# Two tiles per expert at least, expert weight units beside 14 tiles, a turned middle layer and a bank of its own for ranks

### What is the reference?

```python
h = ln(ln(x, pw_g[pathway], pw_b[pathway]), cp_g[comp], cp_b[comp])
t, s = ln(x, tm_g[time], tm_b[time]), ln(x, ms_g[scale], ms_b[scale])
m, n, r = (x + mlp_ln(c)[:, None, :] for c in (memory, noise, resource))
cat = concatenate([w[k] * v for k, v in enumerate((h, t, m, n, r, s))], -1)   # w = softmax(aw)
y = ln(silu(cat @ int_W1 + int_b1) @ int_W2 + int_b2, int_g, int_b)
topw, topi = top_k(softmax(y @ w_gate.T), 2)          # weights divided by their sum
out = x + sum over the two experts e of topw * ((silu(y @ w1[e].T) * (y @ w3[e].T)) @ w2[e].T)
```

### Which lines change?

- An expert has at least two tiles (MIN = 2). So the list of tiles can be up to 46 long (39 before), and the second 128 rows of every region, and the spare rows, are filled with padding early in the token loop.
- 15 units (20 before) are split before the experts; the other 33 (28 before) stand beside the first 14 tiles (7 before). GpSimd splits none; VectorE does all the subtracts.
- A tile's weight and token number are copied into a table, `marks`, with the next tile's preparation, and from there into the two small operands of the output add. The load of a later tile's rows waits for that copy.
- The middle layer is computed with weights as the stationary operand, so that its output comes out turned; the two transposes and the copy after silu fall away.
- The ranks have bank 4 for themselves; logits wait for the tile before's top-two selection and no longer for its slots.
- GpSimd's order in one step near the end of the token loop is the usual one, scatter ahead of root_y.
- The last part of the late weights is loaded after the last logits and no longer after the plan. The plan's tables lie in `cat`.

The core of the diff:

```diff
@@ -30,7 +30,8 @@
-NT = (K * T + K * (P - 1) + (E - K) * P) // P
+MIN = 2
+NT = K * T // P + (E - K) * MIN + K * (MIN - 1)
 ROW = D + 2
@@ -41,9 +42,9 @@
 SHIFT = 2
-SPLIT_A = 11
-SPLIT_B = 20
-BESIDE = E - 1
+SPLIT_A = 9
+SPLIT_B = 15
+BESIDE = MIN * (E - 1)
@@ -385,20 +386,11 @@
-            assert last >= min(E, t.at() + 2) * UNITS
+            assert last >= min(E, (t.at() + 1) // MIN + 1) * UNITS
             return [Unit(u) for u in range(first, last)]
-        def of_pool(u):
-
-            return u.known and u.at() >= SPLIT_B and u.at() % 3 == 2
-
         def wait_unit(engine, u):
-
-            pools = u.at() // 3 - SPLIT_B // 3 + (u.at() % 3 == 2) if u.known and u.at() >= SPLIT_B else 0
-            if of_pool(u):
-                engine.wait_ge(split_lo_p, pools)
-            else:
-                engine.wait_ge(split_lo, u.at(1, 1 - pools))
+            engine.wait_ge(split_lo, u.at(1, 1))
@@ -470,6 +462,15 @@
                 load_tile(t)
+                if t.is_first():
+                    sp.dma_start(pad_rows[:], a["pad_rows"]).then_inc(s_pad, 16)
+                if t.is_first(2) and not t.is_first():
+                    sp.wait_ge(s_pad, 16)
+                    for e in range(E):
+                        row = e * REGION + P
+                        sp.dma_start(routed[row:row + P, :], pad_rows[:]).then_inc(s_second, 16)
+                    sp.dma_start(routed[E * REGION:E * REGION + P, :], pad_rows[:]).then_inc(s_spare, 16)
+                    sp.dma_start(out[T:T + P, :], pad_rows[:, 0:D]).then_inc(s_out0, 16)
                 if t.plus(-2).inside(NTOK):
@@ -480,15 +481,13 @@
                 fill_out(Tile(n // 2, n % 2))
-            sp.dma_start(pad_rows[:], a["pad_rows"]).then_inc(s_pad, 16)
             sp.wait_ge(xn_done, NTOK)
-            sp.wait_ge(s_out0, 16 * NTOK)
+            sp.wait_ge(s_out0, 16 * (NTOK + 1))
             load_late(0)
-            sp.wait_ge(s_pad, 16)
-            sp.dma_start(out[T:T + P, :], pad_rows[:, 0:D]).then_inc(s_out0, 16)
-            sp.dma_start(routed[E * REGION:E * REGION + P, :], pad_rows[:]).then_inc(s_spare, 16)
             sp.wait_ge(out_mm, NTOK)
             load_late(1)
+            sp.wait_ge(logit_mm, NTOK)
+            load_late(2)
             pad_regions(sp, 0, 2)
@@ -499,7 +498,7 @@
                     sp.wait_ge(flip_x, t.at(1, -1))
-                    sp.wait_ge(meta_step, t.at(2, -2))
+                    sp.wait_ge(meta_step, t.at(1, -1))
                     sp.sem_inc(relay_s, 1)
@@ -508,7 +507,6 @@
             load_xs(Tile(0, 1))
-            load_late(2)
             pad_regions(sp, 4, 6)
@@ -603,10 +603,7 @@
             def step(n):
-                works = (2, gather_pw), (1, root_a), (-4, scatter), (-2, root_y), (-3, exp_gap)
-                if isinstance(n.pair, int) and n.at() == NTOK + 1:
-                    works = (-2, root_y), (-4, scatter), (-3, exp_gap)
-                for lag, work in works:
+                for lag, work in ((2, gather_pw), (1, root_a), (-4, scatter), (-2, root_y), (-3, exp_gap)):
                     if n.plus(lag).inside(NTOK):
@@ -628,20 +625,8 @@
-            def rest_of_units(units):
-                for u in units:
-                    if of_pool(u):
-                        pool.wait_ge(split_hi, u.at(1, 1))
-                        nc.gpsimd.tensor_tensor(w_lo[:, bass.ds(u.at(2 * I, I), I)], w_all[:, bass.ds(u.at(I, SHIFT * I), I)],
-                                                w_hi[:, bass.ds(u.at(2 * I), I)], ALU.subtract).then_inc(split_lo_p, 1)
-
-            def expert_step(t):
-                rest_of_units(units_beside(t.plus(1)))
-                add_tile(t)
-
             pool.wait_ge(s_out0, 16 * (NTOK + 1))
-            rest_of_units(units_beside(Tile(0, 0)))
-            pipeline(pool, expert_step, 0, LEAST, BESIDE + 1, 0)
+            pipeline(pool, add_tile, 0, LEAST, 2, 0)
             pool.wait_ge(plan_step, PLAN)
@@ -763,7 +744,7 @@
                             work(n.plus(lag))
-                alive((0, copy_gates), (-2, copy_s1), (-3, affine_y), (2, norm_x))
+                alive((0, copy_gates), (-3, affine_y), (2, norm_x))
                 for u in units_in_step(n):
@@ -823,13 +804,13 @@
             pad_regions(act, 1, 3, 5, 7)
-            for u in units_left[SHIFT:-4]:
+            for u in units_left[SHIFT:-1]:
                 round_unit(u)
...
             round_xs(Tile(0, 0))
-            for u in units_left[-4:]:
+            for u in units_left[-1:]:
                 round_unit(u)
-            pipeline(act, expert_step, 0, LEAST, BESIDE + 1, 0)
+            pipeline(act, expert_step, 0, LEAST, BESIDE + 2, 0)
             tiles_needed(act, tile_count(act), expert_step)
@@ -1158,7 +1138,7 @@
             dve.sem_inc(experts_ready, 1)
-            for u in units_left[:-4]:
+            for u in units_left[:-1]:
                 rest_of_unit(u)
@@ -1182,17 +1162,18 @@
+                nc.vector.tensor_copy(marks[:, bass.ds(t.at(2), 2)], xs[:, t.parity, D:D + 2]).then_inc(meta_step, 1)
+
+            def weigh(t):
+
                 p = t.parity
+                dve.wait_ge(meta_step, t.at(1, 1))
                 if not t.is_first(2):
                     dve.wait_ge(s_add, t.at(16, -16))
-                nc.vector.tensor_copy(tok[p][:], xs[:, p, D + 1:D + 2]).then_inc(meta_step, 1)
-                nc.vector.tensor_copy(weight[:, p:p + 1], xs[:, p, D:D + 1]).then_inc(meta_step, 1)
-
-            def weigh(t):
-
-                p = t.parity
+                nc.vector.tensor_copy(weight[:, p:p + 1], marks[:, bass.ds(t.at(2), 1)]).then_inc(weigh_step, 1)
+                nc.vector.tensor_copy(tok[p][:], marks[:, bass.ds(t.at(2, 1), 1)]).then_inc(weigh_step, 1)
                 dve.wait_ge(d_mm[1], t.at(1, 1))
-                dve.wait_ge(meta_step, t.at(2, 2))
+                dve.wait_ge(weigh_step, t.at(2, 2))
                 nc.vector.tensor_scalar(yo[:, p, :], bank[6][:, 0:D], weight[:, p:p + 1], None, ALU.mult).then_inc(yo_done, 1)
@@ -1205,9 +1186,9 @@
                     rest_of_xs(t.plus(1))
+                    meta(t.plus(1))
                 for u in units[2:3]:
                     rest_of_unit(u)
-                meta(t)
                 hidden(t, 1)
@@ -1315,24 +1295,20 @@
                 pe.wait_ge(s_xt[p], i.pair * 16 + 16)
-                o = bank[3][:, 0:D]
-                mm(o, onehot[0:KR, bass.ds(i.at(P), P)], shifts[:], start=True, stop=False)
-                for f in range(DC):
-                    mm(o, x_t[:, p, f, :], w_x[:, f, :], start=False, stop=False)
-                yield
-                for n, c in enumerate((0, 1, 2, 3, 10, 11)):
-                    last = mm(o, cat[:, p, n, :], w_in[:, c, :], start=False, stop=(n == 5))
-                    if n == 1:
+                for oc in range(DC):
+
+                    o = bank[3][:, oc * P:(oc + 1) * P]
+                    out_cols = slice(oc * P, (oc + 1) * P)
+                    mm(o, shifts[:, out_cols], onehot[0:KR, bass.ds(i.at(P), P)], start=True, stop=False)
+                    for f in range(DC):
+                        mm(o, w_x[:, f, out_cols], x_t[:, p, f, :], start=False, stop=False)
+                    if oc == 0:
+                        yield
+                    for n, c in enumerate((0, 1, 2, 3, 10, 11)):
+                        last = mm(o, w_in[:, c, out_cols], cat[:, p, n, :], start=False, stop=(n == 5))
+                    if oc == 0:
                         yield
                 last.then_inc(in_done, 1)
-
-            def flip_s(i):
-                pe.wait_ge(silu_done, i.at(1, 1))
-                if not i.is_first():
-                    pe.wait_ge(s1t_done, i.at())
-                for f in range(DC):
-                    last = nc.tensor.transpose(bank[4][:, f * P:(f + 1) * P], s1[:, f * P:(f + 1) * P], ident[:])
-                last.then_inc(s1t_mm, 1)
@@ -1358,7 +1334,7 @@
                 if not i.is_first():
-                    pe.wait_ge(slot_step, i.at(SLOTN))
+                    pe.wait_ge(top_step, i.at(TOPN))
                 for f in range(DC):
@@ -1367,15 +1343,17 @@
                 pe.wait_ge(top_step, i.at(TOPN, TOPN))
-                mm(bank[7][:, 0:E], before[:], oh_sum[:, p, :], start=True, stop=False)
-                mm(bank[7][:, 0:E], ones[:], seen[:, p, :], start=False, stop=True).then_inc(rank_mm, 1)
+                if not i.is_first():
+                    pe.wait_ge(slot_step, i.at(SLOTN))
+                mm(bank[4][:, 0:E], before[:], oh_sum[:, p, :], start=True, stop=False)
+                mm(bank[4][:, 0:E], ones[:], seen[:, p, :], start=False, stop=True).then_inc(rank_mm, 1)
             def step(n):
...
                             work(n.plus(lag))
-                alive((0, flip), (-4, rank), (-2, flip_s), (-3, flip_y))
+                alive((0, flip), (-4, rank), (-3, flip_y))
                 inner = integrate(n.plus(-1)) if n.plus(-1).inside(NTOK) else iter(())
```

(39 more changed lines are left out.)

### Where does the old version spend its time?

How to read it: one execution, slowest core, us unless ns; L and a number is a source line. 1 busy time by engine, 2 the same in 40 slices (tenths; PEclk the granted TensorE clock), 3 DMA queues, 4 the chain that set the end, 5 groups by cost and what they waited for, 6 DMA issues and landing times.

```text
span 456.5 us, 10711 instructions
## 1 busy us (share of the span) xinstructions
PE 389.5 (85%) x2496; PEld 270.6 (59%) x2532; DVE 275.8 (60%) x898; ACT 240.3 (53%) x494; POOL 173.7 (38%) x176
## 2 busy tenths in 40 slices
PE   5789989999995157879779999999999999999962
PEld 3367768778874024546446666666666666666541
DVE  2888888778865788878764454544545445443420
ACT  3737666776666087777744453453544535444420
POOL 3535678777555402545532212122121221212121
PEclk9679999999999568999999999999999999999986
DMA  7976677888879642345446656465565655657581
GB/s 256 340 261 185 240 231 262 269 243 274 254 228 332 219 163 54 64 83 96 75 75 115 101 90 117 89 111 105 85 119 93 103 113 84 118 96 96 89 104 14
DMA packets 93971, 69.03 MB, mean 151 GB/s; under 512 B 71032, under 2 KB 88457, under 8 KB 93563
## 3 DMA queue, kind: packets, MB, share of 16 engines
q1 hardware_dynamic: 85338, 55.07, 47.3%
q0 software_dynamic: 8032, 13.15, 15.0%
q10 hardware_dynamic: 576, 0.53, 0.4%
HBM read 39.86 MB, written 12.36 MB: 114 GB/s over the span
## 4 chain that ended last, share of the span: by engine, by line
PE 49%; issue 14%; POOL 11%; DVE 9%; DMA 8%; ACT 5%; SPq 1%; POOLq 1%; DVEq 0%; ACTq 0%
PE bank L1404 15%; PE bank L1402 15%; PE bank L1403 13%; DMA both<-both 5%; POOL routed_rows L585 4%; POOL both L554 2%; POOL q_ L559 2%; PE bank L1411 2%; DVE both L1167 2%; DMA both<-routed_rows 1%; POOL r_y L559 1%; DVE both L1180 1%; POOL pw_idx L551 1%; ACT both L794 1%; PE bank L1282 1%
## 5 line engine op out<-in xcount | busy, mean ns | idle before, releaser
L1402 PE MATMUL bank<-w_all,both 128*128 x576 | 175.1, 310 | 17.4 <-DVE both L1167 7.6
L1404 PE MATMUL bank<-w_all,both 128*128 x576 | 174.7, 310 | 2.0 <-issue 0.2
L1403 PE MATMUL bank<-w_all,both 128*128 x541 | 163.2, 305 | 0.0
L627 POOL DMA_INDIRECT out_rows<-both,tok x36 | 57.7, 1603 | 186.6 <-DVE both L1196 174.3
L1402 PEld LDWEIGHTS bank<-w_all,both 128*128 128x128 f16 x576 | 56.8, 99 | 50.2 <-issue 25.6
L785 ACT CAST both<-both 128x512 f16<-128x512 f32 x72 | 40.7, 565 | 81.0 <-DVE both L1175 64.7
L1180 DVE TENSOR_TENSOR both<-both 128x512 bf16<-128x512 f32 x72 | 50.6, 703 | 48.9 <-ACT both L785 48.9
L1175 DVE TENSOR_TENSOR both<-both,bank 128x512 f32<-128x512 f32 x72 | 44.2, 614 | 56.0 <-PE bank L1404 55.0
L1404 PEld LDWEIGHTS bank<-w_all,both 128*128 128x128 bf16 x576 | 57.0, 99 | 26.9 <-issue 1.3
L1403 PEld LDWEIGHTS bank<-w_all,both 128*128 128x128 f16 x576 | 56.8, 99 | 26.5 <-issue 1.1
L778 ACT ACTIVATE both<-bank 128x512 f32<-128x512 f32 x72 | 38.9, 540 | 45.7 <-PE bank L1404 45.5
(11 more groups left out here) (152 smaller groups left out, 495.3 us busy)
## 6 DMA issues: line engine op xcount, KB each, us to landing
w_all<-in_w_exp SPq DMA_DIRECT2D x16, 1008.0 KB
both<-routed_rows SPq DMA_DIRECT2D x38, 129.0 KB, 2.1
w_all<-in_w_exp SPq DMA_DIRECT2D x2, 2048.0 KB, 9.2
both<-in_x_t SPq DMA_DIRECT2D x16, 128.0 KB
out_rows<-w_all SPq DMA_DIRECT2D x16, 128.0 KB
w_all<-in_x SPq DMA_DIRECT2D x2, 768.0 KB, 11.5
w_all<-in_w_exp SPq DMA_DIRECT2D x1, 1280.0 KB, 7.2
both<-both SPq DMA_TRANSPOSE x72, 3.2
```

What stands on the lines that cost most here:

```text
L627: nc.gpsimd.indirect_dma_start(out, bass.IndirectOffsetOnAxis(ap=tok[t.parity][:, 0:1], axis=0), yo[:, t.parity, :], None, compute_op=ALU. ...
L1402: mm(o, x_hi, w(w_hi, 0), start=first, stop=False)
L1403: mm(o, x_hi, w(w_lo, 1), start=False, stop=False)
L1404: return mm(o, x_lo, w(w_hi, 0), start=False, stop=last)
```

### How fast was the old version?

| what | before |
|---|---|
| time, median of 3 runs (lowest to highest) | 460.72 us (460.51 to 461.07) |
| profiled execution: time, span | 458.31 us, 456.5 us |
| TensorE busy (matmuls) | 389.5 us, 85% |
| VectorE, ScalarE, GpSimd busy | 275.8, 240.3, 173.7 us |
| expert tiles (output adds) | 36 |
| mean of a unit's cast on ScalarE | 0.94 us, x48 |
| mean of a unit's subtract on VectorE, on GpSimd | 1.12 us, x38; 2.13 us, x10 |
| mean of the subtract of a hidden half on VectorE (L1180) | 0.70 us, x72 |

### What was predicted before the run?

The prediction took weight conversion to set the expert stage's pace first and TensorE afterwards. It summed 460.7 - 12 - 3 - 1 = 444.7 us, if no expert has 128 tokens or fewer, and predicted 445 us, range 438 to 459.

### Did it help?

Faster: a run takes 3.0% less time than it did.

| what | before | after |
|---|---|---|
| median (lowest to highest) | 460.62 us (458.73 to 461.07) | 446.43 us (444.72 to 448.39) |
| ratio after to before, 95% interval | | 0.9701 [0.9653, 0.9749] |
| profiled execution: time, span | 458.31, 456.5 us | 448.39, 446.5 us |
| first turn of the 16th token tile (L1299; L1279) | 126.83 | 128.93 |
| last scattered rows landed (157.05 + 3.79; 156.83 + 6.34) | 160.84 | 163.17 |

The kernel is 14.2 us faster by the medians. In the profiled executions, of which the later one is the slowest of its four runs, it is 9.9 us: the experts start 2.4 us later and take 12.4 us less. No expert got an extra tile.

The account below looks back on a forecast made before the run.

Parts of the forecast that it names:

- 12 of those 15 us: Expert stage: spreading 33 units over 14 tiles, about 2.4 a tile instead of 4, saves 12 us of 15 us excess.
- the 2.8 us forecast: Expert stage: after spreading, some 0.2 us of excess was expected to remain in each of 14 tiles.
- The marks let the load of rows go without the output add: Expert stage: the row marks free the load of a tile's rows from the output add; no size given.
- GpSimd's subtract stretches a VectorE one from 0.7 to 2.3 us: Expert tiles with units: beside GpSimd's 2.44 us subtract, a VectorE subtract takes 2.30 us; the page's mean is 0.70.
- The last scatter comes 3 us earlier in spite of the late weights: Drain: scatter ahead of root_y, and ranks not waiting for a bank, bring the last scatter about 3 us earlier.
- The turned layer gains about 1 us, since GpSimd sets the pace: Token loop: two transposes go, but GpSimd sets the pace; 1 us from the last steps, which padding writes may cost again.
- Experts with few tokens might get a second tile: Strongest way to be slower (slower: 0.17): each expert with 128 tokens or fewer gets a padding tile, 7.2 us.
- largest term: Expert stage: the 12 us saving counted for taking GpSimd out and spreading the units over 14 tiles.
- drain term: Drain: the 3 us saving counted for the last scatter coming earlier, in spite of the late weights.

### Why the prediction came out right in size and wrong in its mechanism

The main cause of the 14.2 us is that a tile's weight and token number are copied out a tile earlier, through the table of marks, so that SyncE's queue no longer stands still until the middle of a tile. With the marks alone taken out, the kernel took 460.1 us, as much as before the change. There, as before the change, the load of a later tile's rows waits for that copy, which VectorE makes behind its other work in the tile, and the two transfers that turn the hidden halves stand behind the load in the queue. So the late copy closes two rings. One goes from the load to the turn of the rows, their scaling and split, the next copy and the next load. The other goes from the load's issue to the transfer behind it, ScalarE's cast of the next hidden half into the buffer that the transfer reads, a unit's cast, the scaling and split of the next rows, and the next copy. Beside weight units they took longer than TensorE's own 7.06 us: with the marks out one tile ran from a turn at 237.74 over the copies at 243.28 and the load at 243.65 to the next turn at 245.74, 8.00 us. With the marks the load starts 1.3 us after a turn, and ten of the fifteen turns behind that of tile 1 come 7.06 us or less after the one before.

Which ring carried the loss is shown only in part. In the trace without the marks it was mostly the one through the transfers: of the 106.9 us from the turn of tile 1 to that of tile 14 the chain of waits spends 32.9 us in them and 2.1 in row loads, and ScalarE waited 11.2 us for them between 172 and 242 us, against 0.8 after the change. TensorE's own waits for rows were 3.5 us in that run. In the kernel before, the chain spends 6.5 us in the transfers and 4.2 in row loads, and its other long pieces are VectorE operations beside GpSimd's subtracts (2.0 to 2.3 us). Two runs that were to separate the rings do not. Holding the transfers to the middle of the tile with the rows early took 448.6 us, 2.2 more, but there the transfer followed its copy by 0.11 us and not by 0.86. Loading the rows from GpSimd's queue, without the marks, freed the transfers and took 482.3 us, but its loads came later still. That VectorE waited for the output add ahead of the copy is ruled out: 0.2 us in 130.

Point by point:

- *Eight tiles with units take 9.1 us, a plain one 7.2, and 12 of those 15 us go because the units are spread over 14 tiles.* The expert part lost 12.4 us (290.8 to 278.4), so the size held, but by luck: the spreading was the wrong cause. (A plain tile takes 7.06 us; the 7.2 was one tile's.) With the units beside 7 tiles again and the rest of the change kept, the kernel took 446.0 us. With the units spread but no marks, tiles 1 to 16 took 122.0 us, 16 more than fifteen plain ones (7.06 us each), against 15.5 more before (121.4): nearly twice as many tiles with about half the excess each. The rest was also more than the 2.8 us forecast (0.2 in each of 14 tiles): after the change the same tiles took 110.5 us, 4.6 more than plain ones.
- *The marks let the load of rows go without the output add.* Named, but given no price, and the wait was not the output add (0.2 us): it was the place of the copy, behind VectorE's other work in the tile. This is the term that the sum left out, 13.7 us by the run without the marks.
- *GpSimd's subtract stretches a VectorE one from 0.7 to 2.3 us.* It held: with those subtracts put back alone the kernel took 452.8 us, 6.4 more. The stretched operation lay on the chain of waits before; after the change the mean of this operation, that of the first hidden half, between 180 and 240 us fell from 1151 to 684 ns. The two prices together, 13.7 and 6.4 us, are more than the gain, as the second counts only where the copy is early: with the copy late, GpSimd's subtracts gone and the units spread gained nothing together (460.1 us). The Trainium skill, "SBUF — State Buffer", section "SBUF: two separate sides", says that VectorE, in an operation with two SBUF inputs, and a reading GpSimd operation exclude each other for the whole instruction. The trace agrees: before the change a GpSimd subtract ran from 197.47 to 199.91, and the VectorE subtract that began at 198.18 ended at 200.48, 0.57 us behind it.
- *The last scatter comes 3 us earlier in spite of the late weights.* It missed. From the 16th token tile's first turn to the last scatter's issue it is 27.9 us, 2.3 less than before (30.2), but the scattered rows then took 6.34 us to land instead of 3.79, beside 1280 KB of weights loaded at that time. With that load put back behind the plan, the landing took 4.17 us and the kernel 444.1.
- *The turned layer gains about 1 us, since GpSimd sets the pace.* The pace held: the last nine steps of the token loop (first turn of a token tile to that of the next) took 6.90 us on average after the change and 6.98 before. In the profiled execution the loop still ended 2.1 us later, as one step took 10.05 us (below); where no step did so, with the units beside 7 tiles, it ended 1.0 us earlier (125.81 against 126.83). The turned layer, the ranks' own bank and the order of the scatter were not run apart; in the four profiled variants without such a step the first expert product came at 164.1 to 165.1, against 165.69 before.
- *Experts with few tokens might get a second tile.* None did: 36 adds before and after.

So the 445 us forecast, 1.4 us from the measured 446.4, stood on a sum whose largest term had the right size for the wrong reason, and whose drain term was given back by the load of weights. That the sum came out close is luck.

### What carries over to other kernels?

When a stage's tiles are longer than its busiest engine, follow the chain of waits from one copy, load or transfer round to the next of its kind, and add up that ring before counting work per engine. Here one tiny copy at the wrong place in an in-order stream held a whole queue: a load of rows, and behind it two transfers that had nothing to do with the copy. Less work a tile did not help as long as the copy came late (460.1 us), and copying the two numbers out early opened the rings. A test that holds one of two suspects has to hold it as long as it was held, or it prices something else. A load that is moved into a drain can slow the transfer on which the drain ends, here by some 2 us.

### What did the runs show of the hardware that was not expected?

In the changed kernel's profile TensorE's granted clock fell in the middle of the token loop, where it stayed at 1.00 before the change. Windows after: the stretch, PE, PEld, DVE, ACT and POOL busy, then the granted clock (0.50 is 1.2 GHz, 1.00 is 2.4 GHz), DMA share and GB/s:

```profile
57.00:59.00 2.00, 0.94 (x12) 0.66 (x10) 0.87 (x8) 0.57 (x2) 1.68 (x4) 1.00 0.57 188
59.00:61.00 2.00, 1.20 (x6) 1.14 (x7) 2.00 (x8) 1.79 (x5) 1.18 (x2) 0.67 0.95 270
61.00:63.00 2.00, 2.00 (x8) 1.67 (x8) 1.91 (x13) 0.82 (x2) 1.62 (x2) 0.50 0.99 364
```

Ahead of the fall TensorE had waited 1.67 us for ScalarE. That step took 10.05 us. The same step took 9.9 to 10.1 us in three other profiled variants of the changed kernel, whose granted clock from 60 to 80 us was 0.92 to 0.95, and 8.5 us in four more, where it stayed at 1.00. The wait of 1.7 us stands in all eight, so it alone does not make the clock fall; what else is needed is not shown. In the changed kernel's four runs, 444.7 to 448.4 us, the slowest has the lowest mean clock, 0.934 against 0.945 to 0.953.
